# Thirteen matmuls whose results are not read, placed on TensorE at five phase boundaries

**Profiler page.** The page is one execution under the profiler, slowest core; times in us unless marked ns, Lnnn a source line. Parts: engine busy times, 40 slices in busy tenths (PEclk is TensorE's granted clock), DMA queues, the critical chain, the costliest instruction groups (busy, mean ns, idle before and its releaser), DMA issues. The chain is left out here.

```text
span 1117.9 us, 32371 instructions
## 1 busy us (share of the span) xinstructions
PE 1015.8 (91%) x11812; PEld 806.7 (72%) x11812; DVE 651.2 (58%) x1986; ACT 494.5 (44%) x1049; POOL 389.1 (35%) x470
## 2 busy tenths in 40 slices
PE   2699999999999995999999999868569999999997
PEld 2588888888888884788888888767136666666663
DVE  6657777777777777365454554655953333333335
ACT  4566666666666654433332333321114444444440
POOL 1144444444444440240010100000036666666752
PEclk9999999999999997999999999875569999999999
DMA  6032222222222211100000000039313333333675
GB/s 181 5 63 65 58 60 59 61 58 58 59 60 59 60 38 46 46 1 1 1 2 1 0 0 1 1 106 429 152 53 99 100 101 100 99 101 101 197 209 174
DMA packets 90340, 85.72 MB, mean 77 GB/s; under 512 B 44832, under 2 KB 83168, under 8 KB 89632
## 3 DMA queue, kind: packets, MB, share of 16 engines
q1 hardware_dynamic: 80320, 57.74, 17.6%
q0 software_dynamic: 9120, 26.47, 8.2%
q10 hardware_dynamic: 832, 0.59, 0.3%
HBM read 67.79 MB, written 16.97 MB: 76 GB/s over the span
## 5 line engine op out<-in xcount | busy, mean ns | idle before, releaser
L1806 PE MATMUL ps<-wgu,xT_e 128*128 x380 | 160.2, 544 | 0.3 <-issue 0.3
L1756 DVE COPY aT<-ps 128x256 f32<-128x256 f32 x95 | 40.4, 425 | 163.3 <-PE ps L1815 163.3
L1693 POOL DMA_INDIRECT xg<-token_rows,from_row x95 | 92.2, 970 | 107.8 <-POOLq L1389 77.6
L1698 POOL DMA_INDIRECT pair_rows<-y,to_row x95 | 96.7, 1018 | 59.9 <-ACT y L1727 57.5
L671 ACT ACTIVATE probs<-ps,nmax 128x257 f32<-128x257 f32 x256 | 106.8, 474 | 1.9 <-DVE nmax L734 1.9
L1806 PEld LDWEIGHTS ps<-wgu,xT_e 128*128 128x128 f32 x380 | 72.7, 192 | 41.2 <-issue 36.4
L612 POOL TENSOR_TENSOR cl<-craw,ch 128x514 fp32r<-128x514 f32 x64 | 75.9, 1186 | 70.7 <-ACT ch L660 70.6
L1824 PE MATMUL ps<-wd,aT 128*128 x380 | 97.8, 380 | 0.4 <-ACT y L1727 0.4
L734 DVE TENSOR_REDUCE nmax<-ps 128x2 f32<-128x514 f32 x128 | 87.5, 685 | 6.6 <-PE ps L882 6.6
L861 PE MATMUL ps<-ch,wkv_h 128*128 128x258 f32 x256 | 78.1, 305 | 10.8 <-POOL cl L612 3.4
L1300 PE MATMUL ps<-sWo_hi,o_h 128*128 128x256 f32 x256 | 75.3, 294 | 3.9 <-DVE o_l L1166 3.9
(11 more groups left out here) (265 smaller groups left out, 2502.1 us busy)
## 6 DMA issues: line engine op xcount, KB each, us to landing
craw<-in_ctxT SPq DMA_DIRECT2D x64, 257.0 KB, 2.8
wgu<-in_eGU SPq DMA_DIRECT2D x4, 2560.0 KB, 17.5
wd<-in_eWd SPq DMA_DIRECT2D x1, 6144.0 KB, 34.4
wgu<-pair_rows SPq DMA_DIRECT2D x3, 2048.0 KB, 18.8
vl<-vlast_scratch SPq DMA_DIRECT2D x256, 8.0 KB, 1.7
sraw<-in_sWqkv SPq DMA_DIRECT2D x16, 192.0 KB, 2.5
resid<-in_x SPq DMA_DIRECT2D x4, 512.0 KB, 9.8
self_wraw<-in_sWo SPq DMA_DIRECT2D x2, 1024.0 KB, 9.0
```

The lines of the kernel that those rows point to most:

```text
L1693: nc.gpsimd.indirect_dma_start(out=xg[b][:, :], out_offset=None, in_=rows, in_offset=bass.IndirectOffsetOnAxis(ap=from_row[:, i:i + 1], ax ...
L1698: nc.gpsimd.indirect_dma_start(out=pairs, out_offset=bass.IndirectOffsetOnAxis(ap=to_row[:, i:i + 1], axis=0), in_=y[i % NY][:, :], in_off ...
L1806: last = nc.tensor.matmul(ps[:, i % 2, 0:2 * UW], xT[:, i % NW, c * P:(c + 1) * P], wgu[:, bass.ds(at + c * 2 * CW, 2 * UW)], start=c == 0 ...
```

**Starting point.**

| | before |
|---|---|
| time, median of 3 (lowest to highest) | 1123.89 us (1121.75 to 1124.52) |
| profiled execution: its own time / span | 1119.8 us / 1117.9 us |
| TensorE matmul busy | 1015.8 us (91%) |
| VectorE busy | 651.2 us (58%) |
| ScalarE busy | 494.5 us (44%) |
| GpSimd busy | 389.1 us (35%) |
| mean granted TensorE clock | 0.948 |

**Reference program.**

```python
x = x + xattn(layernorm(x), ctx)     # 16 heads of 16, keys and values from 257 context rows per batch
x = x + attn(layernorm(x))           # 16 query heads of 128, 4 key/value heads, 32 tokens per batch
h = layernorm(x)                     # 2048 tokens
logits = h @ gate_w.T                # 32 experts
w, sel = top-4 of sigmoid(logits), weights softmax(logits) normalised over the four
large = sum over chosen experts of (silu(h Wg) * (h Wu) * w) Wd      # 32 experts, inner width 96
small = the same with 16 shared chunks (sel // 2), inner width 128
x = x + large + 0.05 * small
```

**Modification.** A helper issues fp32 matmuls of the 128x128 identity by itself repeated four times (512 columns), into a PSUM bank that holds nothing needed at that time. No instruction reads the result, and the helper waits for no semaphore and signals none. It is called five times, with 3, 2, 1, 5 and 2 products.

```diff
+def keep_streaming(nc, ps, bank, ident, times):
+
+    for _ in range(times):
+        nc.tensor.matmul(ps[:, bank, :], ident[:, :], ident[:, :].unsqueeze(1).broadcast_to([P, 4, P]), start=True, stop=True)
...
@@ phase_cross, @block.tensor
             values(2, 0, True)
             rounds(pe, one)
+            keep_streaming(nc, ps, 0, ident, 3)
             turn_ints(NT - 1)
             project(NT - 1)
+            keep_streaming(nc, ps, 0, ident, 2)
...
@@ phase_attend, @block.tensor
+            keep_streaming(nc, ps, 0, ident, 1)
             for g in range(3):
                 turn(g)
             project(0, 0, range(SG + 1))
...
@@ phase_route, @block.tensor
+            keep_streaming(nc, ps, 7, ident, 5)
             turn(0)
             pe.wait_ge(g_loaded, 16)
...
@@ phase_tiles, @block.tensor
+            keep_streaming(nc, ps, 5, ident, 2)
             turn_x(0)
             turn_x(1)
```

**After the run.** Faster: a run takes 0.78% less time than it did.

| | before | after |
|---|---|---|
| time, median of 4 (lowest to highest) | 1123.41 us (1121.75 to 1124.52) | 1114.16 us (1112.27 to 1115.49) |
| ratio after / before, 95% interval | | 0.9922 (0.9901 to 0.9942) |
| profiled execution: its own time / span | 1119.8 / 1117.9 us | 1114.4 / 1112.4 us |
| TensorE matmul busy | 1015.8 us | 1022.1 us |
| mean granted TensorE clock | 0.948 | 0.957 |

The change makes the kernel 9.25 us faster by the medians.

The account below looks back on a forecast made before the run. TensorE, at the 1.2 GHz level after waits, was taken as the limit at routing's start. Routing 7.5 us, tiles 2 us and cross-attention's end 0.5 us made 10 us together: 1113.5 us, range 1108 to 1119.

Parts of the forecast that it names:

- Routing: From routing's start, TensorE at 1.2 GHz is the limit; last logits 8 us earlier, leaving 7.5 us once `route(0)` partly limits.
- The fit of the five products: Routing's start: five products at 0.96 us, about 4.8 us, fit the 5.19 us pause, delaying the first transpose a few tenths.
- The tiles: Tiles' start: two products in the pause before the half-speed first gate product bring the clock's rise forward some 4 us, worth 2 us.
- Cross-attention's end and the start of self-attention: Three products at a falling clock cost about 1 us, faster transposes return 1 to 2 us; net 0.5 us gained.
- The way to the other side: Narrow gate products lose the clock, routing gains nothing, products overrun pauses by 1 to 2 us each: about 1127 us; slower 0.05.

**Why the prediction came close: routing sized too small, the tiles too large.**

The main cause of the 9.25 us is the clock of TensorE in routing. With the five products at routing's start alone the kernel took 1114.16 us, the same as with all thirteen; with 14 narrow products of 32 columns there instead it took 1121.98 us against 1122.75 us for the kernel before. The Trainium skill's page "TensorE: Matmul & The Clock Gate", Part 1 under "What's actually happening", states that the throttled rate is the default and activity releases it; the clock of 0.50 behind the unfilled pause and of 1.00 behind the filled one agrees.

**Routing, predicted 7.5 us, measured 8.9.** The mechanism held: TensorE at half rate was the limit, and with the granted clock at 1.00 instead of 0.50 the stretch from routing's first transposition to its last gate product shrank from 20.4 to 11.1 us. VectorE's chain behind it moved up whole: from the first counting product to the last one-hot product it is 46.21 us before and 46.24 after. The term was mis-sized: the prediction took half a microsecond off because VectorE's choice for the first half of the tokens would become the limit in part, and 2 us for pauses in which TensorE waits for ScalarE's copies. The profile after shows VectorE finishing that first choice just as the last logits come (timeline of VectorE: start, duration, operation):

```profile
762.15 0.42 DVE L1541 TENSOR_TENSOR chosen<-rest,key 128x256 fp32r<-128x256 f32 x1
762.49 0.48 DVE L1506 COPY logits<-ps 128x128 f32<-128x128 f32 x2
763.00 0.42 DVE L1529 TENSOR_REDUCE norm_r<-logits 128x8 f32<-128x256 f32 x1
```

The choice's last instruction begins at 762.15 us and the copy of the remaining logits (x2) follows at 762.49 us, while the last gate product ends at 762.59 us. Neither waits for the other to speak of. Counted from the start of routing the last gate product ends 9.0 us earlier than before (762.59 - 747.04 = 15.55 against 768.74 - 744.19 = 24.55 us), where 8 were forecast, and 8.9 of these reached the first gather of the tiles.

**The fit of the five products.** They were priced at 0.96 us each at the full clock, from the tiles' 448-column records; they took (751.45 - 747.08) / 5 = 0.87 us. The first transposition began 4.41 us after the start of routing against 4.17 before, a delay of 0.24 us, as forecast ("a few tenths"). Two errors nearly cancelled in this, which is luck: the products were too dear, and the pause was taken at its full 5.19 us, while routing's products could begin only 1.05 us after the last product of self-attention (the idle time ahead of them in after), which leaves 4.1 us. At 0.96 us each the five would have overrun it by 0.7 us.

**The tiles, predicted 2 us, measured at most half a microsecond.** This is the step that failed: two products in the pause were to bring the rise of the clock forward by some 4 us, worth 2 us. The prediction has the clock fall during the waits; at the tiles it had fallen long before that wait, as in the kernel before it is 0.50 from about 784 us on, and in after the two products ran at half rate (3.75 us). Two windows of the kernel before show the rise (the third number from the end is the granted clock):

```profile
831.00:832.00 1.00, 1.00 (x4) 0.68 (x3) 0.05 (x1) 0.37 (x2) 0.70 (x2) 0.50 0.53 148
832.00:833.00 1.00, 1.00 (x3) 0.46 (x3) 0.64 (x4) 0.37 (x1) 0.84 (x1) 0.97 0.51 143
```

and two of after, the same columns:

```profile
824.00:825.00 1.00, 1.00 (x3) 0.39 (x2) 0.00 (x0) 0.00 (x0) 0.69 (x2) 0.53 0.33 101
825.00:826.00 1.00, 1.00 (x5) 0.60 (x4) 0.28 (x1) 0.63 (x2) 0.70 (x2) 1.00 0.40 134
```

A window's clock between 0.50 and 1.00 places the rise within it. Measured from the first gather (822.93 and 816.87 us) the rise came after about 9.1 us before and 8.1 us with the products. And with no product there at all, in the kernel with routing's five alone, it came after about 7.9 us (first gather at 815.78 us), as two windows of that kernel show:

```profile
823.00:824.00 1.00, 1.00 (x3) 0.31 (x3) 0.00 (x0) 0.00 (x0) 0.69 (x2) 0.66 0.39 111
824.00:825.00 1.00, 1.00 (x6) 0.63 (x5) 0.47 (x2) 0.63 (x2) 0.69 (x2) 1.00 0.31 115
```

So the rise came no earlier with the products than in a kernel without them, and the first gate and up group took 3.35 us before, 3.13 with the products and 3.07 in that kernel without. From the first gather to the last scatter the three profiles have 276.98, 276.53 and 276.39 us. Where the clock did rise early, 2.3 us after the first gather, in the kernel with all products but routing's five, it fell again during the first gate and up product and rose for good 9.1 us after the gather; that stretch took 276.82 us.

**Cross-attention's end and the start of self-attention, predicted a net gain of 0.5 us, measured between about nothing and a gain of 2.8.** The prediction let the three products start at a falling clock and cost about 1 us. In the profile after this is what happened: from the last value products to VectorE's first instruction of self-attention it takes 9.41 us against 8.28, and the faster transposes return 0.7. The rows of before, then of after:

```profile
431.61 0.73 PE L925 MATMUL ps<-v,pT 128*32 128x17 f32 x64 [2.16 <-DVE otile L795]
439.89 0.17 DVE L1214 TENSOR_SCALAR rstd<-mv 128x4 f32<-128x4 f32 x1 [0.32 <-PEq L525]
434.13 1.06 PE L931 MATMUL ps<-v,pT 128*32 128x17 f32 x64 [1.59 <-DVE otile L801]
443.54 0.17 DVE L1222 TENSOR_SCALAR rstd<-mv 128x4 f32<-128x4 f32 x1 [0.41 <-PEq L531]
```

The cost of 1.1 us is clear: the two other kernels without these products, routing's five wide ones alone and the narrow ones, also take 8.28 us. The net loss of 0.4 us, up to the transposition of self-attention's fourth group, is not: there the kernels without the products take 24.46, 24.89 and 24.77 us, and after takes 24.88. In the profile of the kernel with all products but routing's the clock was still at 1.00 when the three began; it then stayed there, the first part took 7.64 us and the whole, up to that transposition, 21.70 us against 24.46. Which of the two an execution meets goes with when the clock falls: by the windows at about 432.7 us before, 1.1 us after the last value products begin, and at about 429.0 us in after, 5.1 us ahead of them, though the instructions up to there are the same. The Trainium skill's page "TensorE: Matmul & The Clock Gate", Part 1 under "What's actually happening", says that the window in which activity is judged is free-running and is not reset when a kernel starts; the different places of the fall agree with that, and no run here controls it. By medians the eight products outside routing added nothing when routing's were there (1114.16 us with and without them, four runs each) and gave a ratio of 0.9983 (0.9972 to 0.9994) when they were not. In all ten runs of the kernel with these eight alone the mean granted clock was higher, 0.951 to 0.957, than in any of the 19 runs of before beside it (0.942 to 0.948), but how often each of the two cases occurs stays open.

**The sum.** Ten microseconds were forecast and 9.25 measured, but by terms that missed on opposite sides: routing 1.4 us more, the tiles at least 1.5 us less. That the total came this close is in part luck. The time forecast, 1113.5 us, also lies 10.4 us below the 1123.89 us known then, 0.4 more than the terms add up to. Both profiles together show less, 5.5 us, because the profiled execution of before, 1119.8 us, is quicker than every one of its timed runs, and 2.5 us of the difference lie ahead of the first added product.

**The way to the other side.** It was that the narrow gate products would not keep the clock up. The clock stayed at 1.00 for the 11.1 us that they and the transposes lasted. It fell about 0.9 us after the last of them, so it is not shown that gate products without transposes would have kept it. Alone in the pause, 14 narrow products lost it at about 747.2 us, 2.5 us after the first of them began.

**What to carry to other kernels.**

Look for a pause of a few microseconds of TensorE behind which a stretch begins that TensorE itself limits, and compare the granted clock on both sides of the pause: what a filler can win is about half the stretch's TensorE time (here 9.3 of 20.4 us), if that stretch does not raise the clock itself. Size the filler from measured records so that it ends where the next real operand arrives, and make it of wide products: five of 512 columns held the clock here, 14 of 32 columns did not. Where the stretch behind the pause waits for another engine or soon raises the clock by itself, as at the tiles here, the filler is worth little.

**What the runs showed of the hardware.**

The same transposes and gate products kept the clock at 1.00 for 11.1 us when they began at it, and did not raise it in 20.4 us when they began at 0.50, though TensorE was busy for 10.00 of 10.00 us from 750 to 760 us before. Work that runs at the full clock without losing it need not be able to raise it. Whether the chip judges the two cases differently is not shown, as at 1.00 the same instructions pass in about half the time, and the clock can have outlasted the work that kept it. In after it fell soon behind the last gate product, which ended at 762.59 us:

```profile
762.00:764.00 2.00, 0.58 (x6) 0.47 (x5) 1.90 (x7) 0.08 (x1) 0.00 (x0) 0.88 0.79 338
```

A mean of 0.88 puts the fall at about 763.5 us. The narrow products did not even delay the fall: with the pause empty it came about 3.5 us after the last 256-column product of self-attention (743.2 to 746.7 us, kernel before), and with 14 narrow products in the pause about 3.6 us after it (743.65 to 747.24 us).

The Trainium skill's page "TensorE: Matmul & The Clock Gate", Part 4 on the transpose in TensorE, says that in one kernel the full clock did not engage for transposes; the 20.4 us at 0.50 agree, with the gate products among them, while the 11.1 us at 1.00 show that the clock outlasted such a mixture.

A TensorE that is busy by the profile can still lose its clock: with the 32-column products, TensorE was busy for 2.00 of 2.00 us from 746 to 748 us, and the clock was at 0.50 by the end of it.
